# A two-layer graph attention kernel: adjacency of two rows packed by GpSimd into one 16-bit word ahead of the TensorE transposes, loads in pieces of 512 columns

### Which function is being tuned?

```python
# x: (4096, 128) float32; adj: (4096, 4096) int32, 0 or 1
def layer0(h, adj, cv, W, a):
    Wh = h @ W
    e = leaky_relu((Wh @ a[:128])[:, None] + (Wh @ a[128:])[None, :], 0.2) + 0.5 * cv[:, None]
    att = softmax(where(adj > 0, e, -9e15), axis=1)
    return elu(att @ Wh)

def layer1(f, adj, Wq, Wk):
    Qn, Kn = cos_normalize(f @ Wq.T), cos_normalize(f @ Wk.T)
    att = softmax(where(adj > 0, Kn @ Qn.T, -9e15), axis=1)
    prop = att @ f                      # rows without an edge keep f
    return 0.5 * prop + 0.5 * f

x = layernorm(x + layer0(x, adj, cv, W, a))
x = layernorm(x + layer1(x, adj, Wq, Wk))
```

### Which lines change?

GpSimd copies the low byte of every adjacency word of the odd row tile into the second byte of the word of the even row tile (`pack`), six units ahead of its other work. The transposed word is then two mask bytes, and a unit takes four transposes; the loads place rows 2p and 2p+1 of a group of 256 on partition p, so that the bytes come out in the order of the rows. VectorE reads the mask as bytes. The adjacency is loaded in eight pieces of 512 columns a block instead of four of 1,024, each in two transfers, into four buffers of half the size.

```diff
+LEAD = 6
-        LOW = STAGE[:, :, :].bitcast(fp16).rearrange("p s (n w) -> p s n w", w=2)[:, :, :, 0]
-        AT = T[:, :, :, :].bitcast(fp16).rearrange("p a b (h i) -> p (a b) h i", h=2)
+        PARTS = STAGE[:, :, :].rearrange("p s (t n) -> p (s t) n", t=2)
+        WORDS = PARTS.bitcast(fp16).rearrange("p t (c j w) -> p t c j w", c=SUBS, w=2)[:, :, :, :, 0]
+        BYTES = PARTS.bitcast(u8).rearrange("p t (c j w) -> p t c j w", c=SUBS, w=4)
+        AT = T[:, :, :, :].bitcast(fp16).rearrange("p a b (s n) -> p (a b) s n", n=P)[:, :, 0:SUBS, :]
...
-            def load(b, q):
-                src = adj[bass.ds(b * ROWS, ROWS), q * CHUNK:(q + 1) * CHUNK]
-                sp.dma_start(STAGE[:, q % 2, :].rearrange("p (c j) -> p c j", j=CHUNK),
-                             src.rearrange("(c p) j -> p c j", p=P)).then_inc(adj_in[q % 2], 16)
+            def load(b, t):
+                for c in range(0, SUBS, 2):
+                    src = adj[bass.ds(b * ROWS + c * P, 2 * P), t * CHUNK // 2:(t + 1) * CHUNK // 2]
+                    sp.dma_start(PARTS[:, t % 4, c * CHUNK // 2:(c + 2) * CHUNK // 2].rearrange("p (w j) -> p w j", w=2),
+                                 src.rearrange("(p w) j -> p w j", w=2)).then_inc(adj_in[t % 4], 16)
...
-                for q in range(QC):
-                    if first and q == 2:
+                for t in range(2 * QC):
+                    if first and t == 4:
                         sp.wait_ge(shifts_ready, 1)
                         flag.append(sp.value_load(FLAG[0:1, 0:1], min_val=0, max_val=1))
-                    if not (first and q < 2):
-                        sp.wait_ge(t_ready, (b * QC + q - 1) * UC)
-                    load(b, q)
-                    if q == QC - 1:
+                    if not (first and t < 4):
+                        sp.wait_ge(t_ready, b * UN + 2 * t - 6)
+                    load(b, t)
+                    if t == 2 * QC - 1:
                         keep_edges(b, 0)
-                    elif not first:
-                        keep_edges(b - 1, q + 1)
+                    elif not first and t % 2 == 1:
+                        keep_edges(b - 1, t // 2 + 1)
...
-            def edges(b, behind):
+            def pack(b, u):
+
+                t = u // 2
+                if u % 2 == 0:
+                    pool.wait_ge(adj_in[t % 4], 32 * (2 * b + t // 4 + 1))
+                    pool.sem_inc(pack_seen, 1)
+                j = slice(u % 2 * 2 * P, (u % 2 + 1) * 2 * P)
+                pool.tensor_copy(BYTES[:, t % 4, 0:SUBS:2, j, 1], BYTES[:, t % 4, 1:SUBS:2, j, 0]).then_inc(packed, 1)
+
+            def edges(b, behind, last=False):
 
                 for u in range(UN):
                     q = u // UC
+                    if u + LEAD < UN:
+                        pack(b, u + LEAD)
+                    elif not last:
+                        pack(b + 1, u + LEAD - UN)
...
+            for u in range(LEAD):
+                pack(0, u)
             pool.wait_ge(shifts_ready, 1)
...
                 nc.vector.scalar_tensor_tensor(
                     out=WM[:, u % 4, :], in0=R[u % 4], scalar=1.0,
-                    in1=AT[:, u % 4, :, :].bitcast(i16).rearrange("p h i -> p (h i)"),
+                    in1=AT[:, u % 4, :, :].rearrange("p s n -> p (s n)").bitcast(u8),
                     op0=ALU.max, op1=ALU.mult).then_inc(w_ready, 1)
...
-                if u % UC == 0:
-                    pe.wait_ge(adj_in[q % 2], 16 * (b * (QC // 2) + q // 2 + 1))
+                pe.wait_ge(packed, g + 1)
                 if not (first and u < 4):
                     pe.wait_ge(w_ready, g - 3)
                 for h in range(2):
-                    for c in range(SUBS):
-                        j0 = c * CHUNK + (2 * (u % UC) + h) * P
-                        last = nc.tensor.transpose(AT[:, u % 4, h, c * P:(c + 1) * P],
-                                                   LOW[:, q % 2, j0:j0 + P], ident16[:, :])
+                    for c in range(0, SUBS, 2):
+                        j = (2 * (u % 2) + h) * P
+                        last = nc.tensor.transpose(AT[:, u % 4, 2 * h + c // 2, :],
+                                                   WORDS[:, u // 2 % 4, c, j:j + P], ident16[:, :])
                 last.then_inc(t_ready, 1)
```

More of the change, by code:

```diff
@@ L181, in build @@
         w_in, a_in, cv_in = sem("w_in"), sem("a_in"), sem("cv_in")
-        adj_in = [sem("adj_in0"), sem("adj_in1")]
+        adj_in = [sem(f"adj_in{t}") for t in range(4)]
         consts, id0 = sem("consts"), sem("id0")
@@ L190, in build @@
         sx_part, sx_chain, sx_ready, mean_psum = sem("sx_part"), sem("sx_chain"), sem("sx_ready"), sem("mean_psum")
-        t_ready, ratio_ready = sem("t_ready"), sem("ratio_ready")
+        packed, t_ready, ratio_ready = sem("packed"), sem("t_ready"), sem("ratio_ready")
         r_free = sem("r_free")
         mask_ready, mask_seen, pool_seen = sem("mask_ready"), sem("mask_seen"), sem("pool_seen")
+        pack_seen = sem("pack_seen")
         sp_seen = sem("sp_seen")
@@ L611, in opening_pool @@
             edges(1, 1)
-            with pool.Fori(2, NB) as b:
+            with pool.Fori(2, NB - 1) as b:
                 edges(b, 2)
+            edges(NB - 1, 2, True)
             return flag[0]
@@ L888, in transposes @@
                 g = b * UN + u
-                q = u // UC
-                if u % UC == 0:
-                    pe.wait_ge(adj_in[q % 2], 16 * (b * (QC // 2) + q // 2 + 1))
+                pe.wait_ge(packed, g + 1)
                 if not (first and u < 4):
```

### Where does the old version spend its time?

The page is one execution under the profiler, slowest core; times in us unless marked ns, Lnnn a source line. Parts: engine busy times, 40 slices in busy tenths (PEclk is TensorE's granted clock), DMA queues, the critical chain, the costliest instruction groups (busy, mean ns, idle before and its releaser), DMA issues.

```text
span 713.0 us, 14346 instructions
## 1 busy us (share of the span) xinstructions
PE 680.2 (95%) x4926; PEld 486.4 (68%) x4926; DVE 555.3 (78%) x958; ACT 519.6 (73%) x756; POOL 174.7 (25%) x166
## 2 busy tenths in 40 slices
PE   6899999999999999999799999899999999999992
PEld 5599999999999999999545444444444444444440
DVE  4675777879797988979487786888787887878884
ACT  2673746776756566676398988798988889898882
POOL 0154453454445454454200100000010100001010
PEclk9999999999999999999999999999999999999997
DMA  8558887778686887768010031211212111121001
GB/s 209 228 196 280 287 285 253 265 255 294 239 286 220 289 290 251 274 236 298 33 60 30 0 107 43 51 54 49 70 46 74 59 44 59 44 59 58 15 0 29
DMA packets 39348, 105.53 MB, mean 148 GB/s; under 512 B 6160, under 2 KB 14736, under 8 KB 39312
## 3 DMA queue, kind: packets, MB, share of 16 engines
q1 hardware_dynamic: 39312, 105.08, 43.1%
HBM read 86.20 MB, written 18.87 MB: 147 GB/s over the span
## 4 chain that ended last, share of the span: by engine, by line
PE 90%; ACT 4%; DVE 3%; DMA 1%; issue 1%; SPq 0%; POOL 0%; DVEq 0%; ACTq 0%; POOLq 0%
PE x_banks L914 33%; PE t_banks L897 8%; PE x_banks L1359 7%; PE t_banks L1349 7%; PE t_banks L1351 7%; PE x_banks L1361 7%; PE x_banks L1360 7%; PE t_banks L1350 7%; PE x_banks L289 2%; DMA x_rows<-in_x_dram 1%; ACT work L1171 1%; DVE work L1263 1%; PE t_banks L850 1%; PE x_banks L298 1%; PE x_banks L283 1%
## 5 line engine op out<-in xcount | busy, mean ns | idle before, releaser
L914 PE MATMUL x_banks<-wh,work 128*128 128x129 f32 x2048 | 257.3, 280 | 1.2 <-ACT r_rows L631 1.2
L914 PEld LDWEIGHTS x_banks<-wh,work 128*128 128x128 f32 x2048 | 241.0, 194 | 1.4 <-ACT r_rows L631 1.3
L601 POOL TENSOR_SCALAR edges_out<-work 128x1024 uint8<-128x1024 int32 x128 | 137.2, 1072 | 186.0 <-DVE work L777 181.6
L1171 ACT ACTIVATE work<-t_banks,p_shift 128x1024 f32<-128x1024 f32 x128 | 142.1, 1110 | 38.4 <-PE t_banks L1351 36.1
L1263 DVE TENSOR_TENSOR work<-work 128x1024 f16<-128x1024 f32 x128 | 156.5, 1222 | 2.9
L1260 DVE CAST work<-work 128x1024 f16<-128x1024 f32 x128 | 88.5, 691 | 65.8 <-ACT work L1171 62.4
L515 ACT ACTIVATE t_banks<-stage 128x1024 f32<-128x1024 uint8 x128 | 131.6, 1028 | 6.3 <-PE t_banks L508 1.7
L777 DVE SCALAR_TENSOR_TENSOR work<-ratio_more,t_banks 128x1024 f32<-128x1024 f32 x64 | 77.8, 1218 | 30.4 <-ACT ratio_more L646 19.2
L1349 PE MATMUL t_banks<-qk_t 128*128 (+1 forms) x256 | 97.1, 379 | 3.8 <-ACT t_banks L515 3.8
L1359 PE MATMUL x_banks<-work,v_parts 128*128 128x512 f16 x256 | 97.0, 379 | 3.7 <-DVE work L1263 3.7
L272 POOL TENSOR_TENSOR rstd<-rstd,minus_half 128x4 f32<-128x4 f32 x16 | 21.8, 1364 | 316.6 <-DVEq L1296 293.3
(11 more groups left out here) (130 smaller groups left out, 513.6 us busy)
## 6 DMA issues: line engine op xcount, KB each, us to landing
stage<-in_adj_dram SPq DMA_DIRECT2D x32, 2048.0 KB, 8.2
edges_t<-edges_out SPq DMA_DIRECT2D x32, 512.0 KB, 8.8
stage<-edges_t SPq DMA_DIRECT2D x32, 512.0 KB, 3.4
x_rows<-in_x_dram SPq DMA_DIRECT2D x4, 512.0 KB, 6.0
out_dram<-y SPq DMA_DIRECT2D x8, 256.0 KB, 2.3
w_ext<-in_L_gnn_W_dram SPq DMA_DIRECT2D x1, 64.0 KB, 1.9
w_raw<-in_L_gnn_Wq_dram SPq DMA_DIRECT2D x1, 64.0 KB, 1.9
w_raw<-in_L_gnn_Wk_dram SPq DMA_DIRECT2D x1, 64.0 KB, 2.0
```

What stands on the lines that cost most here:

```text
L914: last = nc.tensor.matmul(ACC[:, c, 0:P + 1], WM[:, u % 4, i:i + P], V0[:, jt, :], start=(jt == 0 and c % 2 == 0), stop=(jt == NT - 1), sk ...
L1171: nc.scalar.activation(P32[:, slot, :], T[:, slot, :, :].rearrange("p h i -> p (h i)"), ACT.Exp, scale=1.0 / (QK_SCALE * QK_SCALE), bias=P ...
```

### What were the times without the change?

| | |
|---|---|
| median of 3 runs | 716.15 us (712.83 to 717.06) |
| the profiled execution, its time and its span | 714.61 us, 713.0 us |
| TensorE matmul, weight load busy | 95%, 68% of the span |
| VectorE, ScalarE, GpSimd busy | 78%, 73%, 25% |
| chain that ended last | TensorE 90%, ScalarE 4%, VectorE 3% |
| HBM read, written | 86.20 MB, 18.87 MB |
| granted TensorE clock | 0.988 of full speed |

### Did it help?

The edit cost 1.1% of the run time.

The changed kernel takes 723.33 us (median of 4 runs, 721.01 to 724.32) against 715.86 us before (the table's 716.15 us is of three of those four runs): a ratio of 1.0107, with a 95% interval of 1.0086 to 1.0129. It is slower by 7.5 us, where 20 us less were forecast.

What follows compares the result with a forecast made beforehand. TensorE was taken to pace the first layer: 28.8 us saved at most (687 us), less 1.5 to 2.5 us a block of VectorE waiting for GpSimd, leaving about 20 us; 696 us, range 685 to 713.

Steps and rivals of the forecast that it cites:

- what a unit of TensorE saves: First layer, TensorE: four transposes fewer save about 0.225 us a unit, 28.8 us over 128 units, at most to 687 us.
- the copy is cheap for GpSimd: First layer, GpSimd: the 512-byte copy takes 0.6 us, load 1.1 to 1.7 us of a 2.25 us unit, not holding TensorE.
- first step: the block without the copy's cost: First-layer block of 40 us: VectorE needs 34.6 us, near to binding, where TensorE would need 36.4.
- second step: the size of the added wait: VectorE's small operations waiting for a busier GpSimd add 1.5 to 2.5 us, so a block ends at 37 to 38 us.
- The strongest opposing case: GpSimd's strided copy takes 1.6 us, so GpSimd needs 2.7 us a unit: 740 us; slower by over 1% given 0.08.
- The loads: First-layer loads in pieces half as long cost DMA something, but its 75% busy leaves room.

### Why was the prediction wrong?

**The main cause.** The change was forecast to bring 696 us, and it took 723.3. VectorE's scalings and its operations with two SBUF inputs that start beside a GpSimd copy in SBUF stand until that copy has ended: one on 4 elements started 0.06 us after a copy, took 0.67 us and ended with it, where it took 0.19 us before. The packing copy puts 0.79 us in which this can happen into every unit, and VectorE's operations other than its pass over the mask take 3.2 us a block more than with the copy cut. VectorE falls behind in the middle of each block, and TensorE, which was never idle from 60 to 300 us before, waits for VectorE's pass over the mask (18 us of the 200 from 100 us on). With the copy cut to 4 bytes and all else kept, the changed kernel took 701.5 us, so the full copy costs 21.9 us. Such a copy put into the old kernel, where no other engine waits for its result, raised it by 13.5 us to 729.2.

**Right: what a unit of TensorE saves.** Four transposes fewer were put at 0.225 us a unit and 28.8 us in all. A unit on a TensorE that nothing holds went from 2.29 to 2.06 us. With both of GpSimd's passes, the copy and the one that takes the mask as bytes, cut to 4 elements, the blocks took 36.0 us instead of 39.6, which is the forecast's 3.6 us.

**Right: the copy is cheap for GpSimd.** It was put at 0.6 us and took 0.79, and GpSimd's load was not what cost the time: with the copy cut to 4 bytes and a power of 2 elements (0.72 us) in front of it GpSimd was busy 90%, more than the 78% of the changed kernel, and the kernel still took 701.9 us.

**Wrong first step: the block without the copy's cost.** The prediction set VectorE's 34.6 us of work against TensorE's 36.4 us in a block, as if the longer sum decided. But the small operations come in the middle of a block, and some of them stand there beside GpSimd's mask pass. With the copy cut the block took 38.1 us, not 36.4, and TensorE waited 6.3 us of 200 for VectorE. Only with the mask pass cut too was it 36.0. That the buffers of four units are too short to even this out is argued and was not tested. So of the 28.8 us some 14 were to be had (715.7 to 701.5) before the copy cost anything.

**Wrong second step: the size of the added wait.** The prediction saw that VectorE's small operations stand behind GpSimd, and added 1.5 to 2.5 us a block. Its sum is loose here: added to VectorE's 34.6 us this makes 36.1 to 37.1 us, and to TensorE's 36.4 it makes 37.9 to 38.9, where it gives 37 to 38. The copy added 2.9 us in the middle blocks (38.1 to 41.0), and it came on top of a block that VectorE already held at 38.1 us. The second block of the kernel, where that work first appears, went from 36.8 to 40.4 us. The two errors together turn the forecast's 37 to 38 us a block into 41, 1.4 us more than before the change. Over the eight blocks and the opening, the time up to VectorE's last pass of the first layer rose from 341.4 to 349.6 us.

**The strongest opposing case had the right sign by another route.** It took GpSimd's copy for slow enough (1.6 us) to bound the unit by itself, at 740 us. The copy took half of that, and the harm was done on VectorE, so its sign is luck.

**The loads.** They were expected to cost little, and cost nothing that shows: the old kernel with only the loads in pieces of 512 columns took 716.1 us against 715.7, within the noise. The opening of the profiled execution ended 2.3 us later after the change. The run with the new loads alone had 1.6 us of this at an unchanged median, and the one with the copy cut had none, so most of it is put down to variation between executions, which is not shown. One part belongs to the copy: a VectorE operation on 2 elements in the opening took 0.69 us beside it, instead of 0.17.

**Supported by one more run.** With the same copy issued as two instructions of 256 bytes the kernel took 709.2 us, 14 us less than with one instruction and 0.9% less than before the change. A cost by bytes moved would have stayed, and one by GpSimd's busy time would have grown. That run shortened the waits and also moved which operations they hit, and the shares of the two stay open.

### What carries over to other kernels?

Work moved to a GpSimd that is busy 49% was not free here. Look at VectorE's small operations in the trace. Where one on 4 elements takes as long as a whole GpSimd pass, price each new GpSimd copy as a stall of VectorE, at the point of the block where VectorE is densest. An engine that is busy 87% on average, as VectorE with the copy cut, can pace a stage where its work comes in bursts. The stall itself is shown as busy time of VectorE, so that a table of waits does not have it. If the copy must stay, try it in shorter instructions.

### What did the runs show of the hardware?

- A GpSimd byte copy within SBUF, 512 elements a partition at a stride of 4 bytes, took 0.79 to 0.80 us on average, and one of 256 took 0.49 to 0.51 us.
- VectorE's scalings and its operations with two SBUF inputs, of 0.16 to 0.19 us by themselves, took until the end of such a copy when they started beside it (0.67 us beside one of 0.77). A reciprocal on 4 elements took 0.18 us in every run, and the pass that reads its mask from PSUM took 1.21 to 1.22 us in every run.
- A GpSimd power on 2 elements lasted 0.72 us on average without stopping VectorE for that long: operations on 4 and 8 elements that started within it took 0.16 and 0.17 us. How long a GpSimd instruction lasts does not tell how long it stops VectorE.
- Zeroing 16,384 bytes a partition on GpSimd took 13.75 us, and a VectorE scaling of 128 elements that began 5.7 us into it took 8.54 us instead of 0.29.
- The granted clock of the window of 160 to 260 us was 0.98 in the changed kernel, against 1.00 before and with the copy cut. It was at its lower level, 1.2 GHz, for a part of 250 to 260 us (0.95 and 0.71 in its halves), and TensorE had waited for nearly half of the first.
